# Gated cross-attention block: mask added by two 64-row array tiles, and the end of the attention done for two token tiles at once

## Chip, cores and metric

One Trainium2 chip, 8 cores, each with its own copy of the program and its own eighth of the output. The time is the device time in microseconds (us) of the slowest core. Engines in the rows: PE is TensorE's matmul, PEld its weight load, DVE is VectorE, ACT is ScalarE, POOL is GpSimd, SP is the engine that issues the DMAs.

## The reference

For 128 sequences of 64 tokens with 128 features, x gets a gated cross-attention to a context, and then a gated feed-forward layer that picks 8 of 1024 experts per head (product keys).

```python
scores = jnp.einsum('bhqd,bhkd->bhqk', Q, K) * scale + bias   # 16 heads of 8, Q from layernorm(x)
scores = jnp.where(mask[:, None, :, :] == 0, -jnp.inf, scores)
m = jnp.max(scores, axis=-1, keepdims=True)
e = jnp.exp(scores - m)
attn = e / (1.0 + jnp.sum(e, axis=-1, keepdims=True))
out = einsum('bhqk,bhkd->bhqd', attn, V) ... @ W_o.T
x = x + tanh(g_xattn) * out
# feed-forward on z = layernorm(x); it normalises z over ALL tokens (batch statistics) first
x = x + tanh(g_ffn) * ffn(z)
```

## The kernel before

Since the feed-forward layer needs statistics over all 8192 tokens, every core computes the attention of all of them, in 64 token tiles of 128 tokens (two sequences), its own eighth first, and the experts only for its own eighth. Four tiles are a group g of the code (16 groups), for which x is normalised, turned and projected to Q, and the context to K and V.

The attention is a pipeline of 68 steps, written out by hand in the same order on every engine; semaphores tie the engines together. In step k:

- TensorE (`step` of the tensor block): `scores(k)`, which first adds the mask to two PSUM banks (3 and 4) by two matmuls of 512 columns (L900, the identity as weights, the mask with rows of queries as moving data), then 16 score matmuls that use 64 rows of the array each (L906); `values(k-2)` (L928, 32 instructions, into bank 7); `attn_wo(k-4)` (L940, output projection, into bank 7, columns 256 to 383); `probs_T(k-1)` (L916, eight turns of the exponentials); `attn_turn(k-3)` (L935, into bank 0); and, by k modulo 4, a projection of Q (L861), of K (L869), of V (L878), or the turns of z (L889) and x (L856).
- VectorE: the row maximum `smax` (L1210), two subtractions (L1187), the residual of tile k-4 (L1203), `attended(k-2)` (division: L1193 adds 1 to the sums, L1195 reciprocal, L1198 product), then layer-norm statistics of the new X of tile k-4 (`x2_stats`, L1108) and of x ahead (`x_stats`, L1102), and in every fourth step the statistics of z in PSUM (L1144).
- ScalarE: the copies of Q, K, V, context and turned x to SBUF (L686, L688, L708, L681, L682, L675), the copy of the turned exponentials (L760), the exponentials (L765), the copy of the turned attention output (L721).
- GpSimd, once a group, in this order: layer norm of eight rows of statistics (`ln_variance`, `ln_root`, L474 to L500), which waits for the statistics of all new X tiles of group g-2; four normalisations to z (L508); the low part of Q (L521); two normalisations of x; the low part of K (L525); two more; `mask_term(g+1)` (L534), which turns the integer mask into 0 or -1e30 in bf16 for the next group; the low part of the context (L529).
- SP: loads of x, context and mask, and the way of Q and K through DRAM into their row layout.

TensorE waits for `mask_ok` once a group, ahead of the first mask matmul. After step 67 TensorE multiplies the feed-forward weights with the keys (`ffn_keys`, L948), then turns the last z group; the batch statistics and the second part (selection, experts) follow.

Of the kernel before, what the change touches and what calls it, by code (L numbers as in the profile page):

```python
# [6 lines left out]
BF16 = mybir.dt.bfloat16  # L7
# [7 lines left out]
P = 128  # L15
# [10 lines left out]
XPIECE = 8  # L26
FH, NK, K8 = 8, 32, 8
# [80 lines left out]
def gated_block(nc, x, ctx_T, kpos, mask, g_x, g_f, wq_T, wk_T, wv_T, wo_T, gamma, beta, w_ffn, keys_T,  # L108
                key_in_T, key_out, slope_rows, out):
    x_t = x.rearrange("(i c) s d -> (c s) i d", c=2)  # L110
    mask_t = mask.rearrange("(i c) q k -> (c q) i k", c=2)
# [8 lines left out]
    with es:  # L120
# [61 lines left out]
        maskI = carve([P, T, S], I32)  # L182
# [3 lines left out]
        mb = [carve([P, G4, S], BF16) for _ in range(2)]  # L186
# [17 lines left out]
        den = carve([P, H])  # L204
        aT = carve([P, P])
# [93 lines left out]
        def wo_place(i):  # L299

            return PS[:, 7, 2 * P:3 * P] if i < T - 4 else PS[:, 4, 0:P]
# [34 lines left out]
        def _(sp):  # L336
# [114 lines left out]
        def _(pool):  # L451
# [219 lines left out]
        def _(act):  # L671
# [65 lines left out]
            def step(k):  # L737
# [29 lines left out]
                if 3 <= k < T + 3:  # L767
                    attn_out(k - 3)
# [78 lines left out]
        def _(pe):  # L847
# [44 lines left out]
            def scores(i):  # L892
# [27 lines left out]
            def values(i):  # L920
# [3 lines left out]
                wait(pe, attn_ok, i)  # L924
                wait(pe, x2_ok, min(i - 2, T - 4))
                for p in range(HP):
                    for c in range(2):
                        last = pe.matmul(PS[64 * c:64 * c + 64, 7, 18 * p:18 * p + 18], ET[i % 2][:, p, 64 * c:64 * c + 64],  # L928
                                         Vt[g % VBUFS][:, t, c, p], start=True, stop=True)
# [35 lines left out]
            def step(k):  # L965
# [10 lines left out]
                if 4 <= k:  # L976
                    attn_wo(k - 4)
# [475 lines left out]
```

## Time and profile before

| | us |
|---|---|
| median of 3 runs | 447.43 |
| lowest and highest | 446.29, 448.96 |
| the profiled execution's own time | 446.03 |
| its span (slowest core, first to last instruction) | 443.9 |
| spans of the eight cores | 436.6 to 443.9 |
| busy of the span: TensorE matmul, VectorE, ScalarE, GpSimd | 81%, 85%, 59%, 51% |
| attention steps, first to last mask matmul | 34.7 to 291.6 |

The span is the profiled program from its first to its last instruction; the device time has about 2 us around it. A busy share is a mean over parts of the run with different limits.

### The profile page before, as it was taken

Reading aid. Unit: us, or ns where it says so; the run is one execution under the profiler, and the core shown is the slowest. Engines: PE = TensorE matmul, PEld = TensorE weight load, DVE = VectorE, ACT = ScalarE, POOL = GpSimd, SP = SyncE. Lnnn points to the kernel's source line nnn. Section 1 sums busy time; section 2 is a strip of 40 time slices with the busy share of each in tenths; the row PEclk is TensorE's granted clock in tenths of the full one; section 3 lists DMA queues with packets and bytes.
Section 4 is the critical chain, followed back from the end, with each engine's and each line's share of the span. In section 5 each row is a group of like instructions: output and inputs, shape, how many; then the busy total and the mean of one; then the engine's idle time right before and its main releaser. Section 6 shows DMA issues by size and latency. Waiting matters only on the chain.

```text
span 443.9 us, 15057 instructions; the slowest of 8 cores (436.6 to 443.9 us)
## 1 busy us (share of the span) xinstructions
PE 359.7 (81%) x5684; PEld 288.6 (65%) x5684; DVE 379.3 (85%) x1305; ACT 263.5 (59%) x561; POOL 225.7 (51%) x495
## 2 busy tenths in 40 slices
PE   0448999999999999999999998988695131749885
PEld 0224877887887787787788787778472031639885
DVE  5455888999999999999999899983499999999972
ACT  2154888989888888988988986560474111311110
POOL 5831657677688768768768734425113654100000
PEclk9995999999999999999999999996599555657669
DMA  6648643634643643644533424400000000000000
GB/s 159 128 102 187 194 129 93 172 121 107 158 120 86 180 128 102 158 128 101 140 105 95 124 81 124 154 3 1 1 1 1 1 1 1 1 4 3 13 15 25
DMA packets 61655, 38.24 MB, mean 86 GB/s; under 512 B 15632, under 2 KB 54544, under 8 KB 61584
## 3 DMA queue, kind: packets, MB, share of 16 engines
q1 hardware_dynamic: 61584, 37.28, 31.5%
q8 instruction: 46, 0.75, 0.7%
q14 instruction: 25, 0.20, 0.2%
HBM read 27.82 MB, written 9.18 MB: 83 GB/s over the span
## 4 chain that ended last, share of the span: by engine, by line
PE 39%; DVE 26%; ACT 17%; issue 11%; DMA 3%; POOL 2%; SPq 1%; ACTq 0%; DVEq 0%; POOLq 0%
PE PS L916 8%; PE PS L928 7%; ACT AR L765 5%; DVE A L1267 5%; PE PS L940 5%; ACT AR L708 4%; DVE AR L1337 4%; ACT AR L760 4%; PE PS L861 3%; PE PS L900 3%; PE PS L906 3%; DVE AR L1324 2%; PE PS L1075 2%; PE PS L869 2%; DVE AR L1187 2%
## 5 line engine op out<-in xcount | busy, mean ns | idle before, releaser
L760 ACT ACTIVATE AR<-PS 128x512 f32<-128x512 f32 x128 | 69.8, 596 | 42.8 <-PE PS L916 42.1
L1210 DVE TENSOR_REDUCE AR<-PS 128x16 f32<-128x1024 f32 x64 | 77.8, 1216 | 12.9 <-PE PS L906 12.8
L1187 DVE TENSOR_TENSOR AR<-PS,AR 128x512 f32<-128x512 f32 x128 | 82.5, 686 | 2.2
L928 PE MATMUL PS<-AR 128*64 128x18 f32 x2048 | 71.5, 212 | 6.1 <-DVE attn L1198 2.2
L765 ACT ACTIVATE AR<-AR 128x512 f32<-128x512 f32 x128 | 73.7, 632 | 0.0
L928 PEld LDWEIGHTS PS<-AR 128*64 128x64 f32 x2048 | 65.3, 138 | 10.3 <-ACT AR L760 6.2
L916 PE MATMUL PS<-idf,AR 128*128 128x128 f32 x512 | 67.4, 275 | 0.0
L916 PEld LDWEIGHTS PS<-idf,AR 128*128 128x128 f32 x512 | 58.6, 142 | 0.1
L508 POOL TENSOR_SCALAR AR<-X,ln_mean,ln_rstd 128x128 f32<-128x128 f32 x114 | 49.9, 449 | 1.7
L900 PE MATMUL PS<-AR,idb 128*128 128x512 bf16 x128 | 39.2, 387 | 3.7 <-DMA AR<-q_d 3.5
L906 PEld LDWEIGHTS PS<-AR 64*128 64x128 f16 x1024 | 22.2, 115 | 26.8 <-issue 26.8
L1267 DVE TENSOR_TENSOR A<-AR,iota 128x4096 f16<-128x4096 f16 x16 | 36.9, 2312 | 0.0
L838 ACT ACTIVATE AR<-PS 128x512 f16<-128x512 f32 x16 | 9.4, 596 | 41.2 <-PE PS L1056 41.2
L940 PE MATMUL PS<-AR 128*128 128x128 f32 x128 | 31.5, 328 | 2.3 <-DVE X L1203 0.7
L529 POOL TENSOR_TENSOR A<-AR,A 128x512 f16<-128x512 f32 x13 | 15.2, 1166 | 29.5 <-ACT AR L682 29.5
L906 PE MATMUL PS<-AR 64*128 64x64 f16 x1024 | 29.2, 198 | 0.0
L491 POOL TENSOR_TENSOR ln_pow<-ln_var,minus_half 128x8 f32<-128x8 f32 (+1 forms) x19 | 27.9, 1468 | 1.5
L1056 PEld LDWEIGHTS PS<-AR,A 64*128 64x128 f16 x1024 | 18.6, 114 | 14.4 <-DVE A L1267 12.4
L1025 PE MATMUL PS<-idh,planes 128*128 128x128 f16 x80 | 8.3, 299 | 24.2 <-POOL planes L635 13.3
L1056 PE MATMUL PS<-AR,A 64*128 64x16 f16 x1024 | 19.8, 176 | 9.9 <-DVE AR L1376 8.8
L869 PE MATMUL PS<-A 128*128 128x512 f16 x48 | 14.3, 411 | 14.7 <-DVE A L1159 11.7
L525 POOL TENSOR_TENSOR AR<-AR 128x512 f16<-128x512 f32 x14 | 16.4, 1168 | 18.5 <-ACT AR L688 18.3
(132 smaller groups left out, 755.6 us busy)
## 6 DMA issues: line engine op xcount, KB each, us to landing
AR<-k_d SPq DMA_DIRECT2D x96, 64.0 KB, 2.8
AR<-q_d SPq DMA_DIRECT2D x96, 64.0 KB, 3.2
X<-in_x SPq DMA_DIRECT2D x8, 512.0 KB, 6.7
AR<-in_ctx_T SPq DMA_DIRECT2D x16, 256.0 KB, 5.0
k_d<-AR SPq DMA_DIRECT2D x16, 256.0 KB, 2.2
q_d<-AR SPq DMA_DIRECT2D x16, 256.0 KB, 2.2
AR<-in_mask SPq DMA_DIRECT2D x8, 256.0 KB, 3.6
AR<-kpos_d SPq DMA_DIRECT2D x16, 128.0 KB, 3.4
```

The source lines that it names most:

```text
L508: pool.tensor_scalar(dst[:, t, :], X[:, G4 * g + t, :], ln_mean[:, n % 2, i:i + 1], ln_rstd[:, n % 2, i:i + 1], ALU.add, ALU.mult).then_in ...
L760: act.activation(e_sb[:, 512 * n:512 * n + 512], PS[:, 5 + n, :], ACT.Copy).then_inc(e_T_sb, 1)
L765: act.activation(e[:, 512 * n:512 * n + 512], e[:, 512 * n:512 * n + 512], ACT.Exp, scale=1.0 / SCORE).then_inc(probs, 1)
L900: pe.matmul(PS[:, 3 + n, :].rearrange("p (h k) -> p h k", k=S), idb, mb[par][:, t].unsqueeze(1).broadcast_to([P, HG, S]), start=True, stop ...
L906: last = pe.matmul(PS[:, 3 + n, S * h:S * h + S], Qp[par][r, h].rearrange("p c s t -> p (c s) t")[:, :, t], Kp[par][r, h, t], start=False, ...
L916: last = pe.transpose(PS[:, 5 + n, c * P:c * P + P], E[i % 2][:, 2 * p:2 * p + 2, :].rearrange("p h k -> p (h k)"), idf)
L928: last = pe.matmul(PS[64 * c:64 * c + 64, 7, 18 * p:18 * p + 18], ET[i % 2][:, p, 64 * c:64 * c + 64], Vt[g % VBUFS][:, t, c, p], start=Tr ...
L940: pe.matmul(wo_place(i), aT, WoT, start=True, stop=True).then_inc(wo_ok, 1)
L1056: last = pe.matmul(PS[:, 2 * (n % RING) + a, 2 * LO * t:2 * LO * t + 2 * LO], A[r, n % A_SLOTS, u, :, k], Bm[p % 2].rearrange("p u c l k - ...
L1187: dve.tensor_tensor(E[i % 2][:, hs, :], PS[:, 3 + n, :].rearrange("p (h k) -> p h k", k=S), rows(smax[:, hs], S), ALU.subtract).then_inc(s ...
L1210: dve.tensor_reduce(smax, PS[:, 3:5, :].rearrange("p b (h k) -> p (b h) k", k=S), AX.X, ALU.max).then_inc(max_ok, 1)
L1267: dve.tensor_tensor(A[:, n % A_SLOTS], of_unit(hi16[:, p], gi).unsqueeze(2).broadcast_to(shape), iota.unsqueeze(1).broadcast_to(shape), AL ...
```

## The change

The mask comes from the host with the key index along the partitions, tiled twice (64 keys, and the same 64 again), and with the 128 queries along the columns: twice the bytes. Each of the two mask matmuls takes 64 rows of it as weights and a 64 x 64 identity as moving data, in the same 64-row form as the score matmuls. The integer mask lies in three slots of SBUF in place of a place for each tile, and its conversion works on 128 columns a tile in place of 64. Value matmuls of two tiles go side by side into one bank, 7 or 0 in turn; division, turns, the copy, the output projection and the residual are then done for the pair, on VectorE in odd steps, turns and copy in even steps, projection in odd steps. The statistics of new X come in pairs in even steps, the last ones in steps 65 and 67.

```diff
+MASK_SLOTS = 3
@@
-        maskI = carve([P, T, S], I32)
+        maskI = carve([P, MASK_SLOTS, XPIECE, P], I32)
-        mb = [carve([P, G4, S], BF16) for _ in range(2)]
+        mb = [carve([P, G4, P], BF16) for _ in range(2)]
@@
-        def wo_place(i):
-            return PS[:, 7, 2 * P:3 * P] if i < T - 4 else PS[:, 4, 0:P]
+        def tail_bank(pr):
+            return (7, 0)[pr % 2]
+        def wo_place(pr):
+            return PS[:, tail_bank(pr), 2 * P:4 * P]
@@ sync
             def load_mask(n):
-                sp.dma_start(maskI[:, XPIECE * n:XPIECE * n + XPIECE, :],
-                             mask_t[:, XPIECE * n:XPIECE * n + XPIECE, :]).then_inc(in_m[n], 16)
+                wait(sp, mask_ok, XPIECE // G4 * (n - MASK_SLOTS + 1))
+                sp.dma_start(maskI[:, n % MASK_SLOTS], mask_T[:, XPIECE * n:XPIECE * n + XPIECE, :]).then_inc(in_m[n], 16)
@@ gpsimd
-                pool.tensor_scalar(mb[g % 2], maskI[:, G4 * g:G4 * g + G4, :], 0.0, MASKED, ALU.is_equal,
+                n, at = divmod(G4 * g, XPIECE)
+                pool.tensor_scalar(mb[g % 2], maskI[:, n % MASK_SLOTS, at:at + G4], 0.0, MASKED, ALU.is_equal,
@@ scalar
-            def attn_out(i):
-                wait(act, attn_T, i + 1)
-                wait(act, wo_ok, i)
-                act.activation(aT, PS[:, 0, 0:P], ACT.Copy).then_inc(attn_T_sb, 1)
+            def attn_out(pr):
+                wait(act, attn_T, pr + 1)
+                wait(act, wo_ok, pr)
+                act.activation(aT, PS[:, tail_bank(pr), 0:2 * P], ACT.Copy).then_inc(attn_T_sb, 1)
-                if 3 <= k < T + 3:
-                    attn_out(k - 3)
+                if 4 <= k < T + 3 and k % 2 == 0:
+                    attn_out(k // 2 - 2)
@@ tensor, scores
                 for n in range(NR):
+                    r = slice(64 * n, 64 * n + 64)
                     wait(pe, shifted, 2 * (i - 1) + n + 1)
-                    pe.matmul(PS[:, 3 + n, :].rearrange("p (h k) -> p h k", k=S), idb,
-                              mb[par][:, t].unsqueeze(1).broadcast_to([P, HG, S]), start=True, stop=False, skip_group_check=True)
+                    pe.matmul(PS[:, 3 + n, :].rearrange("p (h k) -> p h k", k=S), mb[par][r, t],
+                              idb[r, r].unsqueeze(1).broadcast_to([64, HG, S]), start=True, stop=False, skip_group_check=True)
@@ tensor, values
-                wait(pe, attn_ok, i)
-                wait(pe, x2_ok, min(i - 2, T - 4))
+                if i % 2 == 0:
+                    wait(pe, x2_ok, i // 2 - 1)
+                at = (HD + 1) * H * (i % 2)
@@ tensor, turn and projection
+            def attn_turn(pr):
+                pe.wait_ge(attn_ok, pr + 1)
+                for j in range(2):
+                    last = pe.transpose(PS[:, tail_bank(pr), P * j:P * j + P], attn[:, j].rearrange("p h d -> p (h d)"), idf)
+                last.then_inc(attn_T, 1)
+            def attn_wo(pr):
+                pe.wait_ge(attn_T_sb, pr + 1)
+                for j in range(2):
+                    last = pe.matmul(wo_place(pr)[:, P * j:P * j + P], aT[:, P * j:P * j + P], WoT, start=True, stop=True)
+                last.then_inc(wo_ok, 1)
-                if 4 <= k:
-                    attn_wo(k - 4)
+                if 5 <= k and k % 2 == 1:
+                    attn_wo((k - 5) // 2)
-                if 3 <= k < T + 3:
-                    attn_turn(k - 3)
+                if 4 <= k < T + 3 and k % 2 == 0:
+                    attn_turn(k // 2 - 2)
@@ vector
+            def attended(pr):
+                dve.wait_ge(av_ok, 2 * pr + 2)
+                o = PS[:, tail_bank(pr), 0:2 * (HD + 1) * H].rearrange("p (t h e) -> p t h e", t=2, e=HD + 1)
+                ...
+                dve.tensor_tensor(attn, o[:, :, :, 0:HD], rows(den, HD), ALU.mult).then_inc(attn_ok, 1)
+            def residual(pr):
+                dve.wait_ge(wo_ok, pr + 1)
+                xi = X[:, 2 * pr:2 * pr + 2, :]
+                dve.scalar_tensor_tensor(xi, wo_place(pr).rearrange("p (t d) -> p t d", t=2), gates[:, 2:3], xi, ALU.mult,
+                                         ALU.add).then_inc(x2_ok, 1)
-                if 4 <= k < T:
-                    residual(k - 4)
-                if 2 <= k < T + 2:
-                    attended(k - 2)
-                if k >= T:
-                    residual(k - 4)
+                if k % 2 == 1 and 3 <= k < T + 2:
+                    attended(k // 2 - 1)
+                if k % 2 == 1 and 5 <= k:
+                    residual(k // 2 - 2)
-                if 4 <= k:
-                    x2_stats(k - 4)
-                for i in ((k,), (k,), (k, k + 1), ())[s]:
-                    if i + 2 * XPIECE < T:
+                if k % 2 == 0 and 6 <= k < T:
+                    for i in (k - 6, k - 5):
+                        x2_stats(i)
+                if k == T + 1:
+                    for i in range(T - 6, T - 2):
+                        x2_stats(i)
+                if k == T + 3:
+                    for i in range(T - 2, T):
+                        x2_stats(i)
+                if k % 2 == 0 and k + 2 * XPIECE < T:
+                    for i in (k, k + 1):
                         x_stats(i + 2 * XPIECE)
@@ host
-        "mask": mask,
+        "mask_T": np.tile(mask.reshape(T, 2, S, S).transpose(3, 0, 1, 2).reshape(S, T, P), (2, 1, 1)),
```

## Rows read from the trace of the kernel before

**Rows 1.** Windows: length, busy of PE, PEld, DVE, ACT, POOL; clock, DMA share, GB/s.

```profile
191.00:207.50 16.50, 16.34 (x271) 13.21 (x270) 15.66 (x39) 14.34 (x32) 11.90 (x25) 1.00 0.42 109
```

**Rows 2.** Waits over the whole span: us in total, times, longest.

```profile
ACT AR L760 <- PE PS L916: 42.1, 49, 2.7
```

**Rows 3.** Time line of TensorE's matmuls over one quad: start, length, count.

```profile
195.10 0.59 PE L900 MATMUL PS<-AR,idb 128*128 128x512 bf16 x2
195.62 0.45 PE L906 MATMUL PS<-AR 64*128 64x64 f16 x16
196.01 1.11 PE L928 MATMUL PS<-AR 128*64 128x18 f32 x32
197.05 0.49 PE L940 MATMUL PS<-AR 128*128 128x128 f32 x2
197.38 1.04 PE L916 MATMUL PS<-idf,AR 128*128 128x128 f32 x8
...
199.23 0.59 PE L900 MATMUL PS<-AR,idb 128*128 128x512 bf16 x2
...
200.28 1.11 PE L928 MATMUL PS<-AR 128*64 128x18 f32 x32
...
215.62 0.59 PE L900 MATMUL PS<-AR,idb 128*128 128x512 bf16 x2
```

**Rows 4.** Time line of ScalarE in the same stretch.

```profile
199.14 1.09 ACT L760 ACTIVATE AR<-PS 128x512 f32<-128x512 f32 x2
```

**Rows 5.** Time line of VectorE; in brackets idle time before and its releaser.

```profile
195.81 0.47 DVE L1102 BATCH_NORM_STATS2 ln_in<-X 128x6 f32<-128x128 f32 x2
...
203.09 0.17 DVE L1193 TENSOR_SCALAR AR<-PS 128x16 f32<-128x16 f32 x1
...
203.78 0.28 DVE L1108 BATCH_NORM_STATS2 ln_in<-X 128x6 f32<-128x128 f32 x1
...
204.67 1.23 DVE L1210 TENSOR_REDUCE AR<-PS 128x16 f32<-128x1024 f32 x1 [0.41 <-PE PS L906]
...
207.14 0.34 DVE L1203 SCALAR_TENSOR_TENSOR X<-PS,gates,X 128x128 f32<-128x128 f32 x1
```

**Rows 6.** Time line of GpSimd over one quad.

```profile
216.70 0.22 POOL L474 TENSOR_TENSOR ln_mean<-ln_in 128x8 f32<-128x8 f32 x1
...
226.36 1.16 POOL L525 TENSOR_TENSOR AR<-AR 128x512 f16<-128x512 f32 x1 [1.34 <-ACT AR L688]
...
228.47 1.10 POOL L534 TENSOR_SCALAR AR<-AR 128x256 bf16<-128x256 int32 x1
231.97 1.16 POOL L529 TENSOR_TENSOR A<-AR,A 128x512 f16<-128x512 f32 x1 [2.40 <-ACT AR L682]
```

**Rows 7.** Groups by form, whole span: busy us, mean ns, idle before.

```profile
L1382 DVE SCALAR_TENSOR_TENSOR AR<-PS,gates,X 128x256 f32<-128x256 f32 x4 | 1.9, 481 | 4.0 <-PE PS L1075 4.0
L785 ACT ACTIVATE AR<-PS 128x256 f32<-128x256 f32 x2 | 0.8, 394 | 0.0
```

**Rows 8.** Time line of TensorE: first mask matmuls of groups 2 and 13.

```profile
67.53 0.59 PE L900 MATMUL PS<-AR,idb 128*128 128x512 bf16 x2
...
248.45 0.59 PE L900 MATMUL PS<-AR,idb 128*128 128x512 bf16 x2
```

**Rows 9.** Time line of three engines at the end of the attention.

```profile
295.86 0.28 DVE L1108 BATCH_NORM_STATS2 ln_in<-X 128x6 f32<-128x128 f32 x1
296.29 0.20 POOL L474 TENSOR_TENSOR ln_mean<-ln_in 128x4 f32<-128x4 f32 x1 [10.05 <-DVE ln_in L1108]
...
300.21 1.74 POOL L508 TENSOR_SCALAR AR<-X,ln_mean,ln_rstd 128x128 f32<-128x128 f32 x4
300.56 0.17 DVE L1193 TENSOR_SCALAR AR<-PS 128x16 f32<-128x16 f32 x1 [1.77 <-PE PS L928]
...
303.27 1.06 PE L889 MATMUL PS<-idf,AR 128*128 128x128 f32 x4
...
310.81 1.09 PE L889 MATMUL PS<-idf,AR 128*128 128x128 f32 x4
```

More of the change, by code:

```diff
@@ L203, in gated_block @@
         smax = carve([P, H])
-        den = carve([P, H])
-        aT = carve([P, P])
+        den = carve([P, 2, H])
+        aT = carve([P, 2 * P])
         A32 = A.rearrange("p s u v t -> p (s u v t)").bitcast(F32)
@@ L923, in values @@
                 pe.wait_ge(v_sb, g + 1)
-                wait(pe, attn_ok, i)
-                wait(pe, x2_ok, min(i - 2, T - 4))
+                if i % 2 == 0:
+                    wait(pe, x2_ok, i // 2 - 1)
+                at = (HD + 1) * H * (i % 2)
                 for p in range(HP):
                     for c in range(2):
-                        last = pe.matmul(PS[64 * c:64 * c + 64, 7, 18 * p:18 * p + 18], ET[i % 2][:, p, 64 * c:64 * c + 64],
-                                         Vt[g % VBUFS][:, t, c, p], start=True, stop=True)
+                        last = pe.matmul(PS[64 * c:64 * c + 64, tail_bank(i // 2), at + 18 * p:at + 18 * p + 18],
+                                         ET[i % 2][:, p, 64 * c:64 * c + 64], Vt[g % VBUFS][:, t, c, p], start=True, stop=True)
                 last.then_inc(av_ok, 1)
-            def attn_turn(i):
-                pe.wait_ge(attn_ok, i + 1)
-                wait(pe, attn_T_sb, i)
-                pe.transpose(PS[:, 0, 0:P], attn[:, i % 2].rearrange("p h d -> p (h d)"), idf).then_inc(attn_T, 1)
-            def attn_wo(i):
-                pe.wait_ge(attn_T_sb, i + 1)
-                wait(pe, x2_ok, i)
-                pe.matmul(wo_place(i), aT, WoT, start=True, stop=True).then_inc(wo_ok, 1)
+            def attn_turn(pr):
[8 more added lines that the diff above has]
+                last.then_inc(wo_ok, 1)
             def ffn_keys():
@@ L1188, in shifted_scores @@
                                       rows(smax[:, hs], S), ALU.subtract).then_inc(shifted, 1)
-            def attended(i):
-                dve.wait_ge(av_ok, i + 1)
-                o = PS[:, 7, 0:144].rearrange("p (h e) -> p h e", e=HD + 1)
-                dve.tensor_scalar(den, o[:, :, HD], 1.0, None, ALU.add).then_inc(den_ok, 1)
-                dve.wait_ge(den_ok, 2 * i + 1)
-                dve.reciprocal(den, den).then_inc(den_ok, 1)
-                dve.wait_ge(den_ok, 2 * i + 2)
-                wait(dve, attn_T, i - 1)
-                dve.tensor_tensor(attn[:, i % 2], o[:, :, 0:HD], rows(den, HD), ALU.mult).then_inc(attn_ok, 1)
-            def residual(i):
-                dve.wait_ge(wo_ok, i + 1)
-                xi = X[:, i:i + 1, :]
-                dve.scalar_tensor_tensor(xi, wo_place(i).unsqueeze(1), gates[:, 2:3], xi, ALU.mult,
+            def attended(pr):
+                dve.wait_ge(av_ok, 2 * pr + 2)
+                o = PS[:, tail_bank(pr), 0:2 * (HD + 1) * H].rearrange("p (t h e) -> p t h e", t=2, e=HD + 1)
+                dve.tensor_scalar(den, o[:, :, :, HD], 1.0, None, ALU.add).then_inc(den_ok, 1)
+                dve.wait_ge(den_ok, 2 * pr + 1)
+                dve.reciprocal(den, den).then_inc(den_ok, 1)
+                dve.wait_ge(den_ok, 2 * pr + 2)
+                wait(dve, attn_T, pr)
+                dve.tensor_tensor(attn, o[:, :, :, 0:HD], rows(den, HD), ALU.mult).then_inc(attn_ok, 1)
[3 more added lines that the diff above has]
+                dve.scalar_tensor_tensor(xi, wo_place(pr).rearrange("p (t d) -> p t d", t=2), gates[:, 2:3], xi, ALU.mult,
                                          ALU.add).then_inc(x2_ok, 1)
```

5 lines of the change are left out of this document (2 added, 3 removed).

## The prediction, written before the change was run

> Words used below: a step k is one pass of the attention pipeline over one token tile (64 tiles), a quad is four steps (tiles 4g to 4g+3), M is the start of a step's first mask matmul, and step 0, 1, 2, 3 means k modulo 4.
>
> **What bounds the kernel now.** I read first the busy time by windows. In the middle of the run TensorE works 16.34 of 16.50 us, VectorE 15.66, ScalarE 14.34 and GpSimd 11.90, with the clock at its full level [rows 1]: three engines are nearly full, so the order inside a quad decides, not a share. Second, the waits: ScalarE waits for the transposes in most steps, 42.1 us in all [rows 2]; TensorE is in no long wait of the steady part. Third, the time line of TensorE over one quad [rows 3]: the mask matmuls of step 3 start at 195.10, of step 0 at 199.23, of the next quad's step 0 at 215.62. A quad takes 16.39 us. The reader is to see that TensorE's rows follow each other without a gap except before the value matmuls at 200.28, where scores ended at about 200.14 by the pattern of step 3 (0.91 us after M: 195.10 to 196.01). That wait of 0.14 us is for ScalarE: its copy of the transposed exponentials at 199.14 lasts to 200.23, with no idle time ahead of it [rows 4]. So the steady part is bound by TensorE, with ScalarE a hair behind it, and VectorE 4% behind.
>
> **Masks, two row tiles.** Now the pair lasts 0.59 us with 0.38 for each, so the second starts 0.21 after the first; the first score matmul comes 0.52 after M [rows 3], that is 0.21 for the second mask's stream and about 0.1 more, which I read as the price of going from the full array to the 64-row form. After, both masks can stream together (the trace shows sixteen 64-row score matmuls within 0.45, though it shows no 512-column pair side by side), and the 0.1 stands ahead of the masks in place of behind them. Worth 0.21 a step if they overlap, 0 if they do not, and 0.84 a quad if TensorE stays the bound.
>
> **Division, turn, projection, residual by pairs.** TensorE issues the same turns and projections; they only bunch: odd steps get two projections (0.33 for one, 197.05 to 197.38) and no turn, even steps two turns (0.11 each, from eight in 1.04 with 0.27 for the last) [rows 3]. VectorE: from the first operation of a division to the next instruction is 0.69 (203.09 to 203.78), then the residual, 0.34 long [rows 5], of which I count 0.26, since the next instruction overlaps its end (estimate). The same kind of operation on 256 columns is 0.48 long [rows 7], so 128 columns more cost 0.14: a pair of divisions is 0.69 + 0.14 + 0.04 for the two small operations = 0.87 (1.25 if the reciprocal and its neighbour double), a pair of residuals 0.26 + 0.14 = 0.40. That is 1.27 against 1.90, so 0.32 a step less for VectorE. VectorE was not the bound, so it earns this only where it is. ScalarE copies 256 columns in 0.39 [rows 7] where it now copies 128 twice, which hides.
>
> **What a quad would take without GpSimd.** 16.39 - 0.84 = 15.55. Coming back: the value matmuls of step 0 arrive 0.42 earlier by two masks, but 0.33 later by the second projection that step 3 now has and its missing turn counted against the extra one of step 2; ScalarE's chain up to the copy at 199.14 gets 0.1 to 0.2 longer by the wider copy (estimated from its 0.39, half of which is 0.2). The wait of 0.14 grows to about 0.35. A new wait: the value matmuls of an even step need the residual of the pair before the last, whose bank they take. The residual ends 0.70 + 2.47 + 0.87 + 0.48 = 4.52 after M of an odd step (0.70: mask 0.21 and scores 0.45 and a handover; 2.47: reduce and two subtractions, 204.67 to 207.14 [rows 5]); the value matmuls come 3.9 + 0.6 = 4.5 after it, so up to 0.1 of waiting. The wait that a projection had for ScalarE in step 0 goes. I take 15.7 (bounds 15.55 and 16.39, none of the gain).
>
> **GpSimd, the new loop.** The diff moves two things on GpSimd's path. First, the statistics of the new X of tiles 4g+2 and 4g+3 come in an even step after two residuals, so in step 0 of quad g+2, where the last of them came in step 3 before. GpSimd's layer norm of that quad waits for them. Second, the mask conversion has 512 int32 columns in place of 256. It took 1.10 us for 256, where the first small operation of the layer norm takes 0.22 for 8 [rows 6]; (1.10 - 0.22) / 248 is 3.5 ns a column, so 512 cost 2.0 (bounds: 1.10, if the length did not matter, and 2.2, doubled). Every M of a step 0 waits for this conversion. The loop, from M of step 0: VectorE's reduce at +0.70, first of the two statistics at +3.17, both done after 0.47 more (the two of 195.81) at +3.64 [rows 5]; the handover to GpSimd is 0.15 (295.86 + 0.28 to 296.29) [rows 9], so the layer norm starts at +3.8. From there to the conversion 228.47 - 216.70 = 11.77, of which 1.34 was a wait for ScalarE [rows 6] that is over by then: 10.43. Then 2.0 and a handover to TensorE, which no row shows; I take 0.1, between nothing and the 0.15 above: 3.8 + 10.4 + 2.0 + 0.1 = 16.35. The next M of a step 0 cannot come earlier than 16.35 after this one. Before, this loop had a cover: the layer norm started at 216.70, 1.1 after M, and GpSimd idled 1.34 and 2.40 in the quad [rows 6]. The later start and the longer conversion eat all of it (2.7 + 0.9 against 3.7). So TensorE's gain is turned into a wait for GpSimd: 16.35 a quad against 16.39.
>
> The Trainium skill (GPSIMD Engine Reference, 3.1 Elementwise) gives about 1.8 cycles an element at best for work with one input, 0.77 us for 512 elements. The conversion in this trace, 1.10 us for 256 columns, is far dearer than that. By the page the loop would be shorter than 15.7, and the gain would stay; that is the second rival.
>
> **Transfers.** The mask's loads are 512 KB in place of 256, eight of them, each in long runs. The waits added ahead of them ask for conversions done a quad or more before. A piece is issued after the second quad-mate's k write and read a quad later, so I cost them at nothing; if they collided with the k and q loads, those still land some 4 us ahead of use. SP's later k write (GpSimd's k part comes about 1.4 later in the quad) takes from the same cover.
>
> **The end of the loop.** Here the move of the statistics shows without cover. Tiles 58 and 59 now get theirs in step 65, behind the last division, where tile 59 had its at 295.86. Before, the last division started at 300.56 [rows 9]; take 0.2 off for the shorter way there. Then 0.87 (division), 0.40 (residual of tiles 60 and 61, which stands ahead) and 0.47 (two statistics): 302.1; GpSimd starts at 302.25 in place of 296.29. Its layer norm of four tiles is 3.92 (296.29 to 300.21), the four normalisations 1.74: 307.9. TensorE's turn of quad 14, at 303.27 before, comes at 308.0, and the weight products of the second part stand behind it, then the last turn, 310.81 before, 7.54 behind the turn of quad 14. So the last turn, the batch statistics and everything behind come 4.7 us later. (GpSimd's last layer norm then starts at 307.9 and is done by 312.8, under these products.)
>
> **The sum, on the profiled run's own time (446.03, span 443.9).** The first two quads have no statistics to wait for: 2 x (16.39 - 15.7) = -1.4. Quads 2 to 12: from 67.53 to 248.45 they took 180.9 [rows 8], and now 11 x 16.35 = 179.9: -1.0. Quad 13 has no normalisation of x left for GpSimd, which is 1.75 off its loop: -0.7. The last two are bound by VectorE and the score loop: odd steps 2.47 + 1.27 = 3.74, even ones 2.55 + 0.05 + 0.70 = 3.3, one z statistic of 0.6: 14.7 against 4 x (2.47 + 0.95 + 0.2) + 0.6 = 15.1; I take -0.3 each: -0.6. The end: +4.7. Sum +1.0, so 447.0 on this scale. The median of the runs shown is 447.43, 1.4 above the profiled run, so the forecast is 448.4.
>
> **Rivals.** (1) No new bound by GpSimd's conversion but the same end, price between: the conversion costs 1.1 to 1.5, and a quad falls to 15.7. 11 x 0.65 = 7.2 less: 441. For it: the page's rule, and that one row of 256 columns does not show how it grows. Against: all other operations on GpSimd in this trace grow with their columns. It decides from a conversion of 1.7 down: the loop is then 16.05 and the time 445.1. (2) Slower: the same loop, a little longer. Each 0.1 above 16.35 costs 1.1 us over eleven quads. If the conversion takes its upper bound of 2.2 and the handovers 0.1 more, a quad is 16.65 and the time 451.7. It decides from a loop of 16.47 on, where the time passes 449.7. For it: nothing in the loop has slack, and VectorE's two statistics wait in turn for the reduce. (3) The masks do not overlap: TensorE then has 16.39 less its wait of 0.14, 16.25 a quad, and the reduce and so the loop start 0.21 later: 16.55, which is 2.3 over eleven quads, and 3 x 0.55 = 1.7 is lost at the start and at quad 13: about 452.4. For it: only 64-column pairs are seen side by side. Against: those do start side by side. (4) The end costs nothing, since I misplace the statistics: 443.7.
>
> **Chances.** Forecast 0.42; rival 1 0.24; rival 2 0.15; rival 3 0.10; rival 4 0.09. A measurement of this kernel tells about 0.5% (2.2 us) from no change. Faster by over 0.5% (under 445.2): rivals 1 and 4: 0.33. Slower by over 0.5% (above 449.7): rivals 2 and 3 and 0.05 of the forecast's own: 0.30. Within: 0.37. The forecast's own range is 446 to 450.5; with the rivals 441.5 to 452 leaves out about 2 in 10, the cheapest form of rival 1 and the dearest of rival 3.
>
> **What would show it.** Right: in the steady part TensorE idles a few tenths ahead of the first mask of each quad and the wait is for GpSimd's conversion; the conversion is 2.0 long; GpSimd's waits for ScalarE are gone and one for VectorE's statistics has come; M of step 0 comes every 16.35; the two masks start together and scores 0.21 to 0.25 behind them; the turn of quad 14 is some 4 to 5 us later behind the last scores, with TensorE idle ahead of it. Wrong: quads of 15.7 with no wait on the conversion, a conversion of 1.1 to 1.5, masks 0.21 apart, or a last turn in its old place.

## The result, and the profile after

The changed kernel took 451.52 us (median of 15 runs, 448.34 to 455.29), the kernel before, run beside it, 447.96 (median of 15). The ratio is 1.0084 with a 95% interval from 1.0059 to 1.0108: slower by 0.84%, some 3.7 us. Here and below a ratio is of fast runs alone, which leaves out executions over 1.5% above the fastest of the same kernel, or with one die slower than the other at a lower clock, while a median is of all runs. The forecast was 448.4 against 447.43, +0.2%. The time lies inside the whole range of 441.5 to 452, but past the 450.5 of the forecast's own, on the slower side, which had a chance of 0.30. The profiled execution of the changed kernel took 454.02 us, so it is one of its longer ones; that of before took 446.03.

The lines of core 7 after the change come first, since [rows 1] and [rows 3 to 9] are of core 7 as well. Windows over one quad:

```profile
191.00:207.30 16.30, 15.32 (x274) 12.97 (x270) 14.74 (x30) 14.17 (x30) 12.73 (x25) 1.00 0.36 109
```

TensorE was busy 16.34 of 16.50 us [rows 1] and is now idle for a full microsecond of 16.3. Its time line over one quad shows where:

```profile
194.18 0.39 PE L906 MATMUL PS<-idb,AR 64*128 64x512 bf16 x2 [0.71 <-issue]
...
197.91 0.39 PE L906 MATMUL PS<-idb,AR 64*128 64x512 bf16 x2
198.14 0.43 PE L912 MATMUL PS<-AR 64*128 64x64 f16 x16
198.50 1.11 PE L935 MATMUL PS<-AR 128*64 128x18 f32 x32
...
201.71 0.39 PE L906 MATMUL PS<-idb,AR 64*128 64x512 bf16 x2
...
202.64 1.11 PE L935 MATMUL PS<-AR 128*64 128x18 f32 x32 [0.28 <-DVE X L1212]
...
209.08 0.60 PE L861 MATMUL PS<-idf,AR 128*128 128x128 f32 x4
210.40 0.39 PE L906 MATMUL PS<-idb,AR 64*128 64x512 bf16 x2 [0.73 <-issue]
```

Read the two masks first: the pair is 0.39 long where it was 0.59, and scores begin 0.23 after M where they began 0.52 after it [rows 3]. The two masks do stream together. Then the quad: 194.18 to 210.40 is 16.22 us. And the idle 0.7 us ahead of the first mask of each quad: the profile says "issue" and names no releaser. GpSimd's time line shows what ends just before:

```profile
197.95 0.21 POOL L478 TENSOR_TENSOR ln_mean<-ln_in 128x8 f32<-128x8 f32 x1 [2.63 <-DVE ln_in L1117]
...
208.35 1.95 POOL L539 TENSOR_SCALAR AR<-AR 128x512 bf16<-128x512 int32 x1
210.38 1.17 POOL L533 TENSOR_TENSOR A<-AR,A 128x512 f16<-128x512 f32 x1
```

The conversion ends at 210.30, the mask starts 0.10 later. It is the loop of the prediction: the layer norm starts 3.77 after M of step 0 (197.95 less 194.18), behind a wait for VectorE's statistics that wasn't there before; GpSimd idled for ScalarE instead [rows 6]. Over the whole span of core 2, the slowest, the waits read (us in total, times, longest):

```profile
POOL ln_mean L478 <- DVE ln_in L1117: 52.2, 15, 11.8
ACT AR L765 <- PE PS L922: 47.6, 50, 3.7
...
PEld PS L906 <- issue: 23.0, 37, 3.0
```

VectorE, same stretch of core 7. The first three lines are a division by pairs, the fourth is the residual, the last the statistics of one pair:

```profile
192.54 0.18 DVE L1202 TENSOR_SCALAR AR<-PS 128x32 f32<-128x32 f32 x1
192.75 0.35 DVE L1204 RECIPROCAL AR<-AR 128x32 f32<-128x32 f32 x1
193.14 0.42 DVE L1207 TENSOR_TENSOR attn<-PS,AR 128x256 f32<-128x256 f32 x1
193.48 0.47 DVE L1212 SCALAR_TENSOR_TENSOR X<-PS,gates,X 128x256 f32<-128x256 f32 x1
...
197.34 0.47 DVE L1117 BATCH_NORM_STATS2 ln_in<-X 128x6 f32<-128x128 f32 x2
```

From the first line to the residual it is 0.94 us where the prediction had 0.87 for a pair of divisions.

**The end of the loop**, three engines of core 7, which answers to [rows 9]. The first line is M of step 63; before, it stood at 291.35.

```profile
283.71 0.46 PE L906 MATMUL PS<-idb,AR 64*128 64x512 bf16 x2
...
292.67 0.19 DVE L1202 TENSOR_SCALAR AR<-PS 128x32 f32<-128x32 f32 x1 [3.71 <-PE PS L935]
293.62 0.47 DVE L1212 SCALAR_TENSOR_TENSOR X<-PS,gates,X 128x256 f32<-128x256 f32 x1
294.01 0.86 DVE L1117 BATCH_NORM_STATS2 ln_in<-X 128x6 f32<-128x128 f32 x4
294.64 0.20 POOL L478 TENSOR_TENSOR ln_mean<-ln_in 128x4 f32<-128x4 f32 x1 [11.77 <-DVE ln_in L1117]
...
298.56 1.74 POOL L512 TENSOR_SCALAR AR<-X,ln_mean,ln_rstd 128x128 f32<-128x128 f32 x4
300.44 1.09 PE L894 MATMUL PS<-idf,AR 128*128 128x128 f32 x4 [4.54 <-POOL AR L512]
301.32 6.88 PE L957 MATMUL PS<-A 128*128 128x32 f32 x32
308.01 1.09 PE L894 MATMUL PS<-idf,AR 128*128 128x128 f32 x4
```

Counted from M of step 63, GpSimd's layer norm of quad 14 starts at +10.93 (before +4.94), TensorE's turn of that quad stands at +16.73 (before +11.92) and the last turn at +24.30 (before +19.46). TensorE idles 4.54 us for it, with nothing else to do.

**Something the prediction doesn't have.** In this execution quad 7 is long on five of the eight cores: 17.2, 21.0, 16.5, 20.5 and 18.9 us where the others took 16.2; before, it was 16.4 on all eight. Windows and then TensorE's line of core 2, the longest (columns as in [rows 1]):

```profile
128.00:144.00 16.00, 14.95 (x269) 12.61 (x268) 14.38 (x30) 14.11 (x29) 14.59 (x26) 1.00 0.37 107
...
148.00:156.00 8.00, 7.23 (x129) 5.93 (x128) 7.13 (x15) 7.28 (x15) 4.87 (x11) 1.00 0.95 240
156.00:160.50 4.50, 1.87 (x14) 1.41 (x15) 2.68 (x7) 0.80 (x3) 4.06 (x9) 1.00 0.59 126
160.50:167.70 7.20, 7.20 (x80) 5.92 (x80) 3.29 (x7) 5.17 (x12) 6.08 (x8) 0.53 0.36 117
```

```profile
156.37 0.49 PE L922 MATMUL PS<-idf,AR 128*128 128x128 f32 x3
159.50 0.76 PE L922 MATMUL PS<-idf,AR 128*128 128x128 f32 x5 [2.63 <-issue]
...
161.81 1.90 PE L935 MATMUL PS<-AR 128*64 128x18 f32 x32
163.63 1.97 PE L922 MATMUL PS<-idf,AR 128*128 128x128 f32 x8
```

TensorE stops in the middle of eight transposes that wait for nothing between them. Ahead of the stop the DMA engines are 0.95 busy for 8 us: a 512 KB mask piece, a 512 KB x piece and a context piece are asked for together. The trace also records the program's own fetches, 16 KB each: in this core one began at 144.3 and the next at 157.1, where the rest of this stretch has one every 5 to 10 us; in the cores 4 and 5, also long, the same gap is 11.7 and 12.0. It is 11.6 in core 1 too, whose quad 7 took 16.22. The Trainium skill (Advanced Engine Details and Errata, ISA Cache) has instructions kept in lines of 16 KB, 256 instructions each; by that rule, with some 540 instructions of TensorE a quad, two such fetches a quad are due by estimate. The trace agrees (12 begin between 90 and 180 us in this core, a little over two a quad), though it does not say which engine a fetch is for. After the stop the granted clock is about 0.5, the lower level (1.2 GHz), for 7 us, and the same 32 value matmuls take 1.90 in place of 1.11.

Full DMA engines alone do not do it. The same three pieces are asked for ahead of quads 1, 3, 5 and 9 as well. Of these only quad 1 is ever long, and a stop like this one is in it on one core (core 2, 2.11 us); quads 3, 5 and 9 are long nowhere in this execution. Two such stretches, in core 7 around the start of its quad 7 of 16.21 and in core 2 around the start of its quad 9 of 16.28:

```profile
143.50:151.50 8.00, 7.27 (x129) 5.97 (x128) 7.14 (x15) 7.10 (x14) 4.96 (x10) 1.00 0.97 245
...
186.00:194.00 8.00, 6.98 (x127) 5.68 (x126) 6.84 (x15) 6.88 (x14) 4.92 (x10) 1.00 1.03 252
```

**Where the time went, part by part.** Medians over the eight cores of the profiled executions, in us:

| part | predicted | before | after | difference |
|---|---|---|---|---|
| quads 0 and 1 | -1.4 | 32.8 | 33.3 | +0.5 |
| quads 2 to 12 | -1.0 | 180.8 | 180.0 | -0.8 |
| quad 13 | -0.7 | 15.95 | 15.0 | -0.95 |
| quad 14 and the steps to M of 63 | -0.6 | 26.2 | 25.9 | -0.3 |
| M of step 63 to the end | +4.7 | 152.4 | 158.2 | +5.8 |
| sum | +1.0 | | | +4.3 |

The stretch from the start to the first mask is left out of it; it ends anywhere between 30 and 39 us, whatever the kernel.

Two things hide behind the medians. The -0.8 of quads 2 to 12 is near the -1.0 by luck: on cores 1, 3, 6 and 7, where quad 7 is 16.2 to 16.5, they take 179.0 to 179.3, which would be -1.5 to -1.8, and the long quad 7 of the others lifts the median. And the time is that of the slowest core: in core 2 these quads took 184.5, so the long quad weighs more in this execution's time than in the table.

### The profile page after: what moved, and what is told of

The parts are those of the page before. It is cut to its first block, busy times and chain, and to the rows that moved or that the text cites. A ratio compares the mean times of both kernels' runs of the same rounds, so it can differ in the third digit from the quotient of the medians.

```text
span 451.9 us, 14646 instructions; the slowest of 8 cores (442.1 to 451.9 us)
## 1 busy us (share of the span) xinstructions
PE 351.3 (78%) x5684; PEld 289.5 (64%) x5684; DVE 364.0 (81%) x1177; ACT 261.4 (58%) x529; POOL 240.3 (53%) x495
## 4 chain that ended last, share of the span: by engine, by line
PE 44%; DVE 35%; issue 9%; ACT 4%; DMA 3%; POOL 3%; SPq 1%; DVEq 0%; POOLq 0%; ACTq 0%
PE PS L935 10%; PE PS L922 10%; DVE AR L1219 5%; DVE AR L1196 5%; DVE A L1281 5%; DVE AR L1351 4%; PE PS L906 3%; PE PS L866 3%; PE PS L912 3%; DVE AR L1338 2%; PE PS L1084 2%; PE PS L883 2%; DVE AR L1307 2%; DVE AR L1390 2%; PE PS L948 2%
## 5 line engine op out<-in xcount | busy, mean ns | idle before, releaser
L922 PE MATMUL PS<-idf,AR 128*128 128x128 f32 x512 | 70.8, 283 | 2.6 <-issue 2.6
L478 POOL TENSOR_TENSOR ln_mean<-ln_in 128x8 f32<-128x8 f32 (+1 forms) x19 | 4.1, 217 | 60.9 <-DVE ln_in L1117 52.2
L906 PE MATMUL PS<-idb,AR 64*128 64x512 bf16 x128 | 27.8, 402 | 9.1 <-issue 7.1
L912 PEld LDWEIGHTS PS<-AR 64*128 64x128 f16 x1024 | 28.8, 114 | 6.7 <-issue 1.4
L539 POOL TENSOR_SCALAR AR<-AR 128x512 bf16<-128x512 int32 x16 | 31.3, 1954 | 1.4
L906 PEld LDWEIGHTS PS<-idb,AR 64*128 64x128 bf16 x128 | 7.2, 93 | 34.9 <-issue 23.0
L874 PE MATMUL PS<-A 128*128 128x512 f16 x48 | 14.9, 425 | 15.2 <-DVE A L1168 12.1
```

The lines of the kernel that those rows point to most:

```text
L539: pool.tensor_scalar(mb[g % 2], maskI[:, n % MASK_SLOTS, at:at + G4], 0.0, MASKED, ALU.is_equal, ALU.mult).then_inc(mask_ok, 1)
L912: last = pe.matmul(PS[:, 3 + n, S * h:S * h + S], Qp[par][r, h].rearrange("p c s t -> p (c s) t")[:, :, t], Kp[par][r, h, t], start=False, ...
L922: last = pe.transpose(PS[:, 5 + n, c * P:c * P + P], E[i % 2][:, 2 * p:2 * p + 2, :].rearrange("p h k -> p (h k)"), idf)
```

## The experiments

Each was timed in five rounds beside the kernel before on the same chip, whose median there was 449.0 to 449.4. Quads are given as the usual one of the steady part, read from the first mask matmuls.

**1. The statistics in the odd step, right behind their residual.**

```diff
-                if k % 2 == 0 and 6 <= k < T:
-                    for i in (k - 6, k - 5):
+                if k % 2 == 1 and 5 <= k:
+                    for i in (k - 5, k - 4):
                         x2_stats(i)
-                if k == T + 1:   ...
-                if k == T + 3:   ...
```

> The changed kernel with the statistics of new X back in the odd step of their residual (tiles k-5 and k-4, right behind it). Theory 1, GpSimd's loop (late statistics plus the longer mask conversion) sets the quad and the late statistics delay the end: quads of 15.7 to 15.9 in place of 16.23 to 16.28, and the turn of z quad 14 about 8.3 us behind the turn of quad 13 in place of 13.35; together 5 + 11 x 0.4 = about 9 us less than the changed kernel, ratio to the kernel before 0.988. Rival, the quad of 16.25 is TensorE's and VectorE's own and GpSimd only happens to be as long: the end comes back (5 us), quads stay at 16.2, ratio 0.997.

Measured: 445.53 us, ratio 0.9905 [0.9869, 0.9941]. Quads 15.90; from M of step 63 to the end 152.5. GpSimd's wait for the statistics is gone, and what TensorE waits for in four quads is (core 7, waits of 190 to 255):

```profile
PE PS L935 <- ACT AR L765: 1.6, 4, 0.4
...
PE PS L935 <- DVE X L1212: 1.2, 4, 0.4
```

So the place of the statistics alone turned a gain of 1% into a loss of 0.8%. It is not free: quad 14 and the steps to M of 63 take 27.7 here (median over cores), 1.8 more than in the changed kernel. The quad without GpSimd is 15.9, not 15.7: 0.4 a quad of waiting for ScalarE in step 0, and 0.3 for the residual in step 2.

**2. Only the end undone:** tiles 58 and 59 get their statistics in step 63, behind the residual of their pair, and no longer in step 65 with 60 and 61.

```diff
+                if k == T - 1:
+                    for i in range(T - 6, T - 4):
+                        x2_stats(i)
                 if k == T + 1:
-                    for i in range(T - 6, T - 2):
+                    for i in range(T - 4, T - 2):
                         x2_stats(i)
```

> The changed kernel with one thing moved: the statistics of tiles 58 and 59 in step 63 (behind the residual of their pair) in place of step 65. If the end costs what the trace shows, the turn of quad 14 is back at 8 to 8.5 us behind that of quad 13 and the time is 5 us lower, up to 7 where the clock stays at its higher level under the weight products; quads unchanged at 16.23 to 16.28. Ratio to before 0.994 to 0.998. If the end is hidden elsewhere (the selection waits for something else), no change from 1.008.

Measured: 446.75 us, ratio 0.9947 [0.9916, 0.9979]. Quads as in the changed kernel (16.22 to 16.28). From M of step 63 to the end 152.2 (median over cores), the 158.2 of the changed kernel less 6.0. TensorE's turns, core 7:

```profile
297.33 1.06 PE L894 MATMUL PS<-idf,AR 128*128 128x128 f32 x4
298.18 6.87 PE L957 MATMUL PS<-A 128*128 128x32 f32 x32
304.87 1.09 PE L894 MATMUL PS<-idf,AR 128*128 128x128 f32 x4
```

With M of step 63 at 285.51 these stand at +11.8 and +19.4, their old places, and TensorE has no gap ahead of them. The ratio falls by 1.4 points, 6 us: the end alone is more than the whole loss.

**3. The conversion halved:** from group 2 on only 64 of the 128 query columns of each tile are converted; the other half of the mask holds old values.

```diff
+                q = slice(0, P if g < 2 else S)
-                pool.tensor_scalar(mb[g % 2], maskI[:, n % MASK_SLOTS, at:at + G4], 0.0, MASKED, ...
+                pool.tensor_scalar(mb[g % 2][:, :, q], maskI[:, n % MASK_SLOTS, at:at + G4, q], 0.0, MASKED, ...
```

> The changed kernel, which from group 2 on converts only 64 of the 128 mask columns of a tile (half of the conversion is left out). Theory 1: the conversion is 1.1 in place of 1.95 and sits in the loop, so quads 2 to 12 take 15.6 to 15.8 (the loop would be 15.4), 5 us less in all: ratio 0.997; the end is unchanged. If GpSimd does not set the quad: no change, ratio 1.008.

Measured: 450.53 us, ratio 1.0025 [0.9988, 1.0062]; quads 15.90. The conversion by forms (core 3, whole span):

```profile
L540 POOL TENSOR_SCALAR AR<-AR 128x256 bf16<-128x256 int32 x14 | 15.4, 1100 | 1.2
...
L540 POOL TENSOR_SCALAR AR<-AR 128x512 bf16<-128x512 int32 x2 | 3.9, 1952 | 0.2
```

1.10 us for 256 columns against 1.95 for 512: 0.85 less of conversion, 0.35 less of quad. From there other waits hold it at the 15.9 of experiment 1, reached by another way; the loop was binding, and it binds by 0.35. The ratio to before fell less than eleven times 0.35 over 449 would say (0.9% expected by that, 0.6 measured, which the intervals allow). In the profiled execution quad 7 is long on six cores (up to 22.6), quad 13 took 15.47 where the changed kernel had 15.00, and the slowest core, 3, has quads 3 and 4 of 17.8 and 17.1, with one wait of 1.8 us for a load of Q between them.

**4. Fewer loads:** only three of the eight mask pieces are loaded; later groups use old ones.

```diff
                 if g % 2 == 0 and g // 2 + 1 < T // XPIECE:
-                    load_mask(g // 2 + 1)
+                    if g // 2 + 1 < MASK_SLOTS:
+                        load_mask(g // 2 + 1)
```

GpSimd's wait for a piece is then for the last one loaded.

> The changed kernel, which loads only the first three of eight mask pieces and uses them again (five loads of 512 KB are left out). Theory 2, the doubled mask loads fall together with those of x and context and hold up TensorE's program fetch: the stretched quad 7 (up to 20.97 us on one core, with TensorE idle for no wait shown and the clock at its lower level after it) is gone, quads 2 to 12 all 16.2 to 16.3 on every core, 2 to 3 us less on the slowest core, ratio 1.002. Quad 1 keeps its two loads and may stay long. If the loads do not matter: still one or two long quads, ratio 1.008.

Measured: 450.31 us, ratio 1.0041 [1.0009, 1.0073]. Quads unchanged at 16.2, and quad 7 is 16.2 to 16.3 on all eight cores. The mask loads have a part in the long quad 7. The ratio lies between the two that were expected, 1.002 and 1.008. The time's gain on the changed kernel is 0.4 points, the size of the uncertainty of the two ratios together (0.4).

**5. The masks alone,** on the kernel before: half-array masks, pieces of 512 KB, conversion of 512 columns; the tail stays one tile at a time (the mask part of the diff, nothing else).

> The kernel before with only the mask part of the change (half-array mask tiles, masks loaded as 512 KB pieces, conversion of 512 columns); division, transposes, projection, residual and statistics stay one tile at a time. Theory (the two mask tiles overlap; GpSimd's loop is set by the late statistics of the pairs, which are not here): the conversion of 1.95 us starts with the first mask matmul of a quad plus some 1.1 us as before, GpSimd's loop stays below TensorE's, so a steady quad falls from 16.39 to 15.5 to 15.9 us, quad after quad, and from a quad's last mask matmul to the end it takes what it takes before. Ratio 0.978 to 0.985, taking in one or two quads stretched by 1 to 3 us while the 512 KB pieces land. Rival (the tiles do not overlap where the old tail stands between them, or the longer conversion binds by itself): quads stay at 16.2 to 16.4, ratio 0.995 to 1.005.

Measured: 444.83 us, ratio 0.9937 [0.9893, 0.9981]. Quads 16.10, so 0.29 of the 0.84 was earned. Neither theory had that. The time line, core 7:

```profile
187.84 0.29 DVE L1200 TENSOR_TENSOR attn<-PS,AR 128x128 f32<-128x128 f32 x1
...
188.39 1.11 PE L930 MATMUL PS<-AR 128*64 128x18 f32 x32
...
196.57 1.11 PE L930 MATMUL PS<-AR 128*64 128x18 f32 x32 [0.42 <-ACT AR L761]
```

The value matmuls, which write where the division of the tile before reads, start 0.26 after its last product ends, in steps 2 and 3 alike (here step 2), and 0.54 after the scores began where before it was 0.39 [rows 3]: VectorE, 4% behind before, is late now. In step 0 ScalarE is, by 0.42. By steps 0 to 3 the quad was 4.41, 3.91, 3.93, 4.13 and is 4.54, 3.68, 3.89, 3.99: only step 1 earns its 0.21. The rest of the masks' gain went to the two engines that stood a hair behind TensorE. Quad 7 is 16.1 to 16.2 on all cores, although the same pieces are asked for in the same groups. But the stop is here too, in another quad: core 5's quad 3 took 22.95, behind the same three pieces, though the full stretch ends some 7 us ahead of the stop. The stretch and TensorE's lines:

```profile
86.00:92.00 6.00, 5.34 (x76) 3.94 (x76) 5.83 (x16) 5.88 (x13) 4.59 (x10) 1.00 0.95 232
```

```profile
97.89 0.82 PE L918 MATMUL PS<-idf,AR 128*128 128x128 f32 x6
101.89 0.44 PE L918 MATMUL PS<-idf,AR 128*128 128x128 f32 x2 [3.18 <-issue]
```

This profiled execution, with core 5 its slowest, took 450.71 us; the other five took 444.44 to 446.24.

**6. The pairs alone:** the changed kernel with the masks, loads and conversion of before.

> The changed kernel with the masks of before (full-array mask matmuls, conversion of 256 columns, loads of 256 KB), so the pairs alone. Theory: each step's masks cost 0.21 more than in the changed kernel, so TensorE's quad is 15.91 + 0.84 = 16.7 if the waits measured without the GpSimd loop stay, or 16.4 if they shrink; GpSimd's loop would be 16.25 - 0.85 = 15.4 and does not bind. Steady quads 16.2 to 16.7; the end 5 us later as in the changed kernel; no stretched quad 7, since the mask pieces are those of before. Ratio 1.006 to 1.016. Rival (the pairs themselves save TensorE time, and the changed kernel's loss is all of the masks' side): quads 15.9 or below, ratio under 1.002.

Measured: 450.77 us, ratio 1.0039 [1.0008, 1.0069]; quads 16.15; M of step 63 to the end 158.7. The waits of four quads show that GpSimd waits and nobody for it:

```profile
POOL ln_mean L478 <- DVE ln_in L1115: 12.9, 4, 3.2
```

The quad is a little under my bounds (16.2 to 16.7), and so is the ratio (1.006 to 1.016): the pairs take 0.24 off by themselves. Step 0 falls from 4.41 to 3.98, as its values and its projection no longer wait for ScalarE (0.7 and 0.8 us in four quads of the kernel before), and steps 1 and 3 grow by 0.1 each for the second projection. Masks alone 16.10, pairs alone 16.15, both without the GpSimd loop 15.90. Here the whole cost is the end.

**7. As 1, with the residual ahead of the division** on VectorE.

```diff
+                if k % 2 == 1 and 5 <= k < T:
+                    residual(k // 2 - 2)
                 if k % 2 == 1 and 3 <= k < T + 2:
                     attended(k // 2 - 1)
-                if k % 2 == 1 and 5 <= k:
+                if k % 2 == 1 and T <= k:
                     residual(k // 2 - 2)
```

> The changed kernel with the statistics of a pair in the odd step behind its residual (as in the run that took 15.91 us a quad) and the residual placed ahead of the division of the next pair on VectorE in that odd step. Theory: of the 15.91 us, 0.27 was the values' wait for the residual, which now comes 0.9 us earlier; quads 15.6 to 15.7, 60 or so steps, ratio to the kernel before 0.981 to 0.986. Rival (the division, now 0.5 later, makes the transposes of the next step late and the wait only changes its place): quads stay at 15.9, ratio 0.989 to 0.993.

Measured: 439.84 us, ratio 0.9767 [0.9720, 0.9813], better than expected. Quads 15.56. Step 2 falls from 3.89 to 3.55, step 0 from 4.20 to 4.09, step 3 gives 0.12 back: TensorE's second mask there starts 0.13 after the first, since it waits for VectorE's second subtraction. In the profiled execution quad 7 was long on five of the eight cores (16.5 to 22.3). It is the longest of the six, 446.49 us, and not among the four of the ratio (436.10 to 441.89). Its slowest core, 4, was held up in another way, with quads 2 and 3 of 20.4 and 17.8 (core 4, waits of 60 to 110):

```profile
PE PS L906 <- DMA AR<-q_d: 5.2, 2, 4.7
```

That is a load of Q that TensorE's first mask waited for.

**8. As 7, with the x pieces asked for in odd groups,** apart from the mask pieces.

```diff
+                if g == 1:
+                    load_x(3)
...
-                    if g // 2 + 3 < T // XPIECE:
-                        load_x(g // 2 + 3)
+                if g % 2 == 1 and (g + 1) // 2 + 3 < T // XPIECE:
+                    load_x((g + 1) // 2 + 3)
```

> As the run with the residual first, but the 512 KB pieces of x are asked for in odd groups, apart from the 512 KB pieces of the masks, which are asked for in even groups. Theory (a stretched quad comes from two pieces that land together and hold up TensorE's instruction fetch): quad 7 is not stretched on more than one or two cores, where it was on five to seven with the two pieces in one group; ratio 0.975 to 0.981. Rival (the mask pieces alone, or the instruction stream alone, do it): the same number of stretched quads, perhaps in another quad; ratio that of the run with the residual first, within 0.002.

Measured: 438.37 us, ratio 0.9769 [0.9736, 0.9803]. Quad 7 is 15.3 to 15.4 on all eight cores. So keeping the pieces apart takes the long quad away, as expected; the time that was to come with it (another 0.5%) did not: the ratio is that of experiment 7, which both the theory and the rival allowed for. Since the ratio of 7 leaves out its two longest executions (446.49 and 443.78 us), the two ratios do not tell what a long quad costs in the timed runs. This is the best version, level with 7, 2.3% faster than before and 3.1% faster than the changed kernel.

**9. As 8, with ScalarE's second context activation behind the exponentials** of its step, against the 0.3 to 0.4 wait in step 0.

```diff
-                act.activation(cT[g % 2], cT[g % 2], ACT.Copy, scale=CTX_SCALE).then_inc(c_hi, 1)
...
+                if 1 <= k and s == 2 and g + 3 < NG:
+                    c_scaled(g + 3)
```

> As the run with the loads apart (15.56 us a quad), but ScalarE's second context activation (128x512, 0.61 us) of each quad stands behind the exponentials of its step instead of ahead of the evacuations of the transposed probabilities. Theory (of the 15.56 us, 0.3 to 0.4 is the values' wait for these evacuations in step 0): the wait goes and steady quads fall to 15.2 to 15.3; GpSimd gets the scaled context 2.3 us later, which its loop still holds; ratio 0.968 to 0.973. Rival (GpSimd's context product, its normalisation behind it and VectorE's reduction take over): quads stay at 15.5 or grow, with a wait of GpSimd for ScalarE above 3 us a quad; ratio 0.975 to 0.985.

Measured: 443.57 us, ratio 0.9892 [0.9858, 0.9927], slower than 8. The wait in step 0 did go (4.09 to 3.73), and step 1 took it back (3.79 to 4.10). Its masks, core 7, the third of these lines:

```profile
192.40 0.52 PE L914 MATMUL PS<-idb,AR 64*128 64x512 bf16 x2
...
196.57 0.39 PE L914 MATMUL PS<-idb,AR 64*128 64x512 bf16 x2
...
200.30 0.68 PE L914 MATMUL PS<-idb,AR 64*128 64x512 bf16 x2
```

A pair 0.68 long is one whose second mask waits 0.3 for VectorE's second subtraction. Quads 15.54 in place of 15.56: by this line VectorE now holds step 1. And GpSimd, which gets the context later, falls behind in the first third: behind a quad 4 of 15.2, quad 5 is 17.7 on all eight cores, and quad 6 is 16.8 to 18.2 on six. In core 7 TensorE's turns of x wait 0.56 for GpSimd in quad 5, and the next first mask 1.36. In just these two quads GpSimd also fills the experts' `planes` with zeros, 2.23 us each; in experiment 8 it does so too, but there GpSimd waited only 1.2 us for the context, and these quads were not long. That is the rival in kind. It cost more than its range (0.975 to 0.985), and its sign, a wait of GpSimd for ScalarE above 3 us a quad, is not there in the steady part, where the wait is 2.1.

## Why the prediction was right and where it was wrong

**GpSimd's loop: right, term by term.** Layer norm at +3.8 (3.77), 10.43 to the conversion (10.40), conversion 2.0 (1.95), handover 0.1 (0.10): 16.35 was forecast for 16.22. The terms as they stand there add up to 16.3, so about 0.05 of the difference is the sum's own. Experiments 1 and 3 take the loop away at either end of it, and the quad falls to 15.90 both times. The page's figure (the Trainium skill, GPSIMD Engine Reference, 3.1 Elementwise) would have made the conversion 0.77; the trace has 1.95. Extrapolating from the row by its columns was the better guide. In the prediction's text the page's case is called the second rival; it is the first of the list.

**Masks: right.** They start together, and scores come 0.23 behind M. The 0.1 ahead of the masks is there: in step 3 M comes 0.76 after the start of the twelve projections L883 (204.83 to 205.59), and before 0.67 after the same ones (194.43 to 195.10). Worth 0.21 a step, but experiment 5 shows what the prediction didn't price: with the tail one tile at a time, 0.55 of the 0.84 goes to VectorE and ScalarE. The pairs, whose own value I had put at nothing while TensorE is the bound, earn 0.24 alone. The two together earn 0.49 without GpSimd's loop (experiment 1), and 0.83 with the residual ahead (experiment 7).

**The quad without GpSimd: 15.7 forecast, 15.9 measured.** The term for step 0's wait was 0.35 and is 0.4; the term for the residual was "up to 0.1" and is 0.28 (the line at 202.64). There the residual ended 4.58 after M of the odd step where 4.52 was worked out (197.91 to 202.02 + 0.47 = 202.49); a handover of 0.15 to TensorE, which I had left out, comes on top, and the values would have been ready 4.4 after it, not 4.5 (a step of 3.80 and 0.59 from M to values). Experiment 7 removes it.

**The end: mechanism right, the term 1.1 short.** On core 7 GpSimd's start was forecast 5.96 later and came 5.99 later; the turn of quad 14 came 4.81 later and the last turn 4.84, for a forecast of 4.7. On three of the eight cores the last turn came 1.9 later still (6.7). There the clock had held its full level before, and the weight products took 3.66 to 3.82 where they took 6.87 on the other five; after the 4.3 to 5.1 us in which TensorE now idles they take 6.87 on all eight. I had read the 7.54 between the last two turns from core 7, which is one of those five. But that does not make the median of +5.8, for the other five cores alone have the same +5.8. The rest lies behind the last turn: from there to the end it is 133.9 (median over cores) where it was 132.9. Experiment 1, whose last turn is not late, has 132.6 to 135.2 there, so this 1.0 may be scatter between executions; its cause stays open.

**Transfers "cost nothing": wrong.** This is the step that failed. I asked whether a piece lands in time, and had the loads of K and Q land some 4 us ahead of use. The runs showed two costs in place of nothing.

First, TensorE stops amid transposes or value matmuls that wait for no operation (2.6 us in the changed kernel, up to 3.2 in experiment 5), behind 6 to 8 us of nearly full DMA engines (right behind in the changed kernel, some 7 us later in experiment 5). In profiled executions quad 7 was long in 5 or 6 of 8 cores (the changed kernel, experiments 1, 3, 7) and in 2 of 8 in experiment 2, quad 3 in 1 of 8 in experiment 5, and quad 7 in none of 16 where the mask pieces were left out or kept apart (4, 8). So the mask pieces together with the others have a part in it, but full engines do not suffice, as the quads 5 and 9 above show. That TensorE waits for its program is what the late fetch suggests; it wasn't isolated, and core 1 has as late a fetch without a stop. What else it needs stays open.

Second, a load of Q came late in two profiled executions, by 1.8 us in experiment 3 and by 4.7 in experiment 7, each time on the slowest core.

What this costs on average is not shown. Experiment 4 puts it at 0.4 points, no more than its uncertainty; a single execution whose slowest core has the stop is some 5 us longer (450.71 against 444.44 to 446.24 in experiment 5).

**The first two quads: the gain of 1.4 did not come** (+0.5 in the changed kernel, -1.1 in experiment 2, which is the same program until step 63). Quad 1 took 17.9 to 19.6 on six cores in the one and was that long on one core in the other. These quads vary from execution to execution by more than the term, and I took it as sure.

Together: +1.1 at the end and +1.9 at the start are what separates the sum of the table from the forecast. The timed +3.7 is a little less than the table's +4.3; the spans of the two profiled executions differ by more, 8.0 (451.9 and 443.9), since they are those of the slowest cores.

## What to carry to other kernels

When several engines are within a few per cent of full, a saving on the first one is worth only the distance to the next: cost each part with the others' order fixed, and look at what a batched operation makes late (statistics one or two steps later cost a loop and the end, and moving them back turned 0.8% slower into 1% faster, with the residual ahead of the division 2.3%). Batching by pairs costs nothing in the steady part where a consumer has slack, as in experiment 6, and all of its delay at the end of the loop, where nothing covers it. A group's first instruction that idles on "issue" in each round is best explained by looking at what ends just before it on the other engines.

## What the hardware showed unexpectedly

- A conversion of int32 to bfloat16 on GpSimd costs 1.10 us for 256 columns and 1.95 for 512, 3.3 ns a column.
- Two 64-row matmuls of 512 columns on the two halves of the array start 0.00 to 0.01 us apart, where two full-array ones start 0.216 apart.
- A reciprocal of 16 columns takes 0.25 us on VectorE (experiment 5's kernel), of 32 columns 0.35.
- TensorE can stop for 2.6 us (3.2 in experiment 5) amid transposes that are all ready, behind DMA engines at a share of 0.95 for 8 us (6 us, and some 7 us ahead of the stop, in experiment 5). In the changed kernel its clock then runs at the lower level for another 7 us, so that a stop of 2.6 makes a quad 4.7 longer. Stretches as full pass in other quads and cores without a stop.
